# A new order and new start addresses for the SBUF tensors of a hypergraph convolution kernel

**Profiler page.** One profiled execution on the slowest core, in us unless ns is written; L12 is line 12 of the kernel. 1 busy time (PEld: TensorE's weight loads), 2 busy tenths in 40 slices (PEclk: granted clock), 3 DMA queues, 4 the chain that ended last, 5 costly groups with the idle time before them and its releaser, 6 DMA issues.

```text
span 358.6 us, 10695 instructions
## 1 busy us (share of the span) xinstructions
PE 341.0 (95%) x2964; PEld 337.6 (94%) x2964; DVE 319.6 (89%) x1082; ACT 245.1 (68%) x588; POOL 217.8 (61%) x268
## 2 busy tenths in 40 slices
PE   2889999999999999999999999999999999999982
PEld 2779999999999999999999999999999999999971
DVE  4899889999999999999999999999999999999984
ACT  3476566777767767776676777667677776767644
POOL 3766756655676565567657555765665577566430
PEclk9999999999999999999999999999999999999998
DMA  7522221231223112133311212222122222210002
GB/s 243 156 60 62 58 90 63 58 91 59 88 88 88 58 58 88 58 88 88 88 61 56 88 62 84 88 88 65 56 84 70 76 88 88 58 53 6 29 32 88
DMA packets 15262, 27.33 MB, mean 76 GB/s; under 512 B 1649, under 2 KB 2321, under 8 KB 15249
## 3 DMA queue, kind: packets, MB, share of 16 engines
q1 hardware_dynamic: 15248, 27.17, 24.7%
HBM read 18.78 MB, written 8.39 MB: 76 GB/s over the span
## 4 chain that ended last, share of the span: by engine, by line
PE 91%; DVE 5%; ACT 2%; issue 1%; DMA 1%; ACTq 0%; DVEq 0%
PE zr L390 16%; PE ys L416 16%; PE aps L372 9%; PE ys L421 8%; PE zr L395 8%; PE qs L433 8%; PE zr L404 7%; PE aps L355 4%; PE aps L357 4%; PE aps L377 4%; PE qs L438 4%; PE ts L341 2%; DMA adj_in<-in_adj_dram 1%; DVE r_lo L639 1%; DVE hb_lo L719 0%
## 5 line engine op out<-in xcount | busy, mean ns | idle before, releaser
L965 POOL TENSOR_TENSOR hb_hi<-ht,edge_inv 128x512 fp32r<-128x512 f32 x32 | 33.5, 1046 | 75.4 <-DVE edge_inv L706 75.4
L390 PE MATMUL zr<-w_hi,p_hi 128*128 128x256 f32 x256 | 64.9, 278 | 0.8 <-ACT p_hi L872 0.8
L390 PE MATMUL zr<-w_lo,p_hi 128*128 128x256 f32 x256 | 64.8, 277 | 0.0
L988 POOL TENSOR_TENSOR x_lo<-x_in,x_hi 128x512 fp32r<-128x512 f32 x32 | 41.4, 1292 | 36.1 <-ACT x_hi L884 36.1
L416 PE MATMUL ys<-w_hi,r_hi 128*128 128x256 f32 x256 | 62.4, 278 | 0.5 <-ACT r_hi L855 0.5
L416 PE MATMUL ys<-w_lo,r_hi 128*128 128x256 f32 x256 | 62.2, 278 | 0.0
L844 ACT CAST y_hi<-y 128x256 fp32r<-128x256 f32 x64 | 26.0, 407 | 52.0 <-DVE y L658 52.0
L850 ACT ACTIVATE r<-v 128x512 f32<-128x512 f32 x64 | 40.3, 630 | 26.5 <-DVE v L557 26.4
L958 POOL TENSOR_TENSOR y_lo<-y,y_hi 128x256 fp32r<-128x256 f32 x64 | 47.3, 739 | 14.9 <-ACT y_hi L844 13.6
L563 DVE BATCH_NORM_STATS2 st<-r 128x6 f32<-128x512 f32 x64 | 44.2, 691 | 9.9 <-ACT r L850 9.7
L557 DVE SCALAR_TENSOR_TENSOR v<-zr,node_inv,b_all 128x512 f32<-128x512 f32 x64 | 47.6, 745 | 3.2 <-PE zr L395 1.2
(11 more groups left out here) (89 smaller groups left out, 1005.3 us busy)
## 6 DMA issues: line engine op xcount, KB each, us to landing
adj_in<-in_adj_dram SPq DMA_DIRECT2D x32, 256.0 KB, 2.7
x_in<-in_x_dram SPq DMA_DIRECT2D x32, 256.0 KB, 2.6
out_dram<-out_sb SPq DMA_DIRECT2D x32, 256.0 KB, 2.0
w_in<-in_L_gnn_W_dram SPq DMA_DIRECT2D x2, 512.0 KB, 5.5
gamma_all<-in_L_gnn_gamma_dram SPq DMA_DIRECT2D x1, 256.0 KB, 6.0
b_all<-in_L_gnn_b_dram SPq DMA_DIRECT2D x1, 256.0 KB, 8.5
beta_all<-in_L_gnn_beta_dram SPq DMA_DIRECT2D x1, 256.0 KB, 8.7
b_all<-in_L_gnn_b_dram SPq DMA_DIRECT2D x1, 128.0 KB, 7.6
```

What stands on the lines that cost most here:

```text
L390: pe.matmul(z_ps[t][:, cols], p_hi[:, k, at], w[:, k, cols], start=(k == 0 and w is w1_hi), stop=False)
L988: pool.tensor_tensor(x_lo[:, :, :], x_in[j % 2][:, :, :], x_hi[:, :, :].bitcast(F32), ALU.subtract).then_inc(x_lo_done, 1)
```

**Timings so far.**

- median of 3 runs: 361.41 us
- the profiled execution: 360.41 us, span 358.6 us, clock 0.997
- TensorE matmul busy: 341.0 us (95%), 2964 instructions
- VectorE busy: 319.6 us (89%), 1082
- ScalarE busy: 245.1 us (68%), 588
- GpSimd busy: 217.8 us (61%), 268
- DMA: 27.33 MB, mean 76 GB/s
- chain that ended last: PE 91%, DVE 5%, ACT 2%, issue 1%, DMA 1%

**Computes.**

```python
def hypergraph_conv(x, adj, W, b):
    H = (adj != 0).astype(x.dtype)
    w = adj.reshape(N, -1)[:, :C]              # first row of adj
    xw = einsum('ncd,hd->nch', x, W)
    Dn = einsum('nce,ne->nc', H, w);  Dn = where(Dn > 0, 1/Dn, 0)
    Be = H.sum(axis=1);               Be = where(Be > 0, 1/Be, 0)
    m = Be[:, :, None] * einsum('nce,nch->neh', H, xw)
    return Dn[:, :, None] * einsum('nce,neh->nch', H, m) + b

h = relu(hypergraph_conv(x, adj, W1, b1))      # 256 -> 512
h = layer_norm(h, gamma, beta)
y = hypergraph_conv(h, adj, W2, b2)            # 512 -> 256
z = x + (y + x)
out = (z - mean(z)) / sqrt(var(z) + 1e-5)      # over the last axis
```

**Patch.** The SBUF tensors are allocated in another order. `ones` is moved back, and a new tensor `fill` of 96 bytes, which nothing uses, stands where the matmul operands begin. Those follow in one row (weights, A, `ht`, `hb`, x, p, r, y and their low parts), then what the other engines alone work on, then the tensors of the setup and the small ones. The rows of `hb_hi` grow from C + 2 = 258 elements to 2 C = 512 (2 KB), of which the same 258 are read. No instruction, semaphore or transfer is added or removed.

```diff
--- before.py
+++ after.py
@@ -66,61 +66,70 @@
 
         ident = sb("ident", [P, P])
         ident_b = sb("ident_b", [P, P], BF16)
+        eps = sb("eps", [P, 1])
+        fill = sb("fill", [P, 24])
+
+
+        w1_hi = sb("w1_hi", [P, DT, DH], F32R)
+        w1_lo = sb("w1_lo", [P, DT, DH], F32R)
+        w2_hi = sb("w2_hi", [P, HT_, DO], F32R)
+        w2_lo = sb("w2_lo", [P, HT_, DO], F32R)
+        a_hi = [sb(f"a_hi{j}", [P, CT, C], F32R) for j in range(2)]
+        a_lo = [sb(f"a_lo{j}", [P, CT, C], F32R) for j in range(2)]
+        ht = sb("ht", [P, ET, C], F32R)
+        hb_hi = sb("hb_hi", [P, ET, 2 * C], F32R)
+        hb_lo = sb("hb_lo", [P, ET, C], F32R)
+        x_hi = sb("x_hi", [P, CT, DI], F32R)
+        x_lo = sb("x_lo", [P, CT, DI], F32R)
+        p_hi = sb("p_hi", [P, DT, C], F32R)
+        p_lo = sb("p_lo", [P, DT, C], F32R)
+        r = sb("r", [P, CT, DH])
+        r_hi = sb("r_hi", [P, HT_, C], F32R)
+        r_lo = sb("r_lo", [P, HT_, C], F32R)
+        y_hi = sb("y_hi", [P, CT, DO], F32R)
+        y_lo = sb("y_lo", [P, CT, DO], F32R)
+        h = sb("h", [P, CT, C], BF16)
+
+
+        x_in = [sb(f"x_in{j}", [P, CT, DI]) for j in range(2)]
+        adj_in = [sb(f"adj_in{j}", [P, CT, C]) for j in range(2)]
+        res = [sb(f"res{j}", [P, CT, DO]) for j in range(2)]
+        t_sb = [sb(f"t_sb{j}", [P, CT, DO]) for j in range(2)]
+        out_sb = [sb(f"out_sb{j}", [P, CT, DO]) for j in range(2)]
+        x2 = sb("x2", [P, CT, DO])
+        v = sb("v", [P, CT, DH])
+        y = sb("y", [P, CT, DO])
+        b1_all = sb("b1_all", [P, DH])
+        b2_all = sb("b2_all", [P, DO])
+        beta_w2 = sb("beta_w2", [P, DO])
         ones = sb("ones", [P, P])
-        eps = sb("eps", [P, 1])
+        edge_w = sb("edge_w", [P, ET, N, 2], F32R)
+
+
         w1_in = sb("w1_in", [P, HT_, DI])
         w2_in = sb("w2_in", [P, OT, DH])
         gamma_all = sb("gamma_all", [P, DH])
         beta_all = sb("beta_all", [P, DH])
         wrow_in = sb("wrow_in", [N, C])
-        b1_all = sb("b1_all", [P, DH])
-        b2_all = sb("b2_all", [P, DO])
-        edge_w = sb("edge_w", [P, ET, N, 2], F32R)
-        w1_hi = sb("w1_hi", [P, DT, DH], F32R)
-        w1_lo = sb("w1_lo", [P, DT, DH], F32R)
         w2_g = sb("w2_g", [P, OT, DH])
+        w2_c = sb("w2_c", [P, OT, DH])
+        w2_b = sb("w2_b", [P, OT, DH])
+        beta_rep = sb("beta_rep", [P, OT, P])
         w2_part = sb("w2_part", [P, OT, DH // SUMS])
         w2_sum = sb("w2_sum", [P, OT])
         w2_shift = sb("w2_shift", [P, OT])
-        w2_c = sb("w2_c", [P, OT, DH])
-        w2_b = sb("w2_b", [P, OT, DH])
         beta_col = sb("beta_col", [P, OT])
-        beta_rep = sb("beta_rep", [P, OT, P])
-        w2_hi = sb("w2_hi", [P, HT_, DO], F32R)
-        w2_lo = sb("w2_lo", [P, HT_, DO], F32R)
-        beta_w2 = sb("beta_w2", [P, DO])
-
-
-        x_in = [sb(f"x_in{j}", [P, CT, DI]) for j in range(2)]
-        adj_in = [sb(f"adj_in{j}", [P, CT, C]) for j in range(2)]
-        res = [sb(f"res{j}", [P, CT, DO]) for j in range(2)]
-        t_sb = [sb(f"t_sb{j}", [P, CT, DO]) for j in range(2)]
-        out_sb = [sb(f"out_sb{j}", [P, CT, DO]) for j in range(2)]
-        a_hi = [sb(f"a_hi{j}", [P, CT, C], F32R) for j in range(2)]
-        a_lo = [sb(f"a_lo{j}", [P, CT, C], F32R) for j in range(2)]
-        node_inv = [sb(f"node_inv{j}", [P, CT]) for j in range(2)]
-
-
-        h = sb("h", [P, CT, C], BF16)
-        ht = sb("ht", [P, ET, C], F32R)
+
+
         edge_n = sb("edge_n", [P, ET])
         edge_n1 = sb("edge_n1", [P, ET])
         edge_inv = sb("edge_inv", [P, ET])
         edge_inv_hi = sb("edge_inv_hi", [P, ET], F32R)
         edge_inv_lo = sb("edge_inv_lo", [P, ET])
-        hb_hi = sb("hb_hi", [P, ET, C + 2], F32R)
-        hb_lo = sb("hb_lo", [P, ET, C], F32R)
+        node_inv = [sb(f"node_inv{j}", [P, CT]) for j in range(2)]
         node_w = sb("node_w", [P, CT])
         node_w1 = sb("node_w1", [P, CT])
         node_r = sb("node_r", [P, CT])
-        x_hi = sb("x_hi", [P, CT, DI], F32R)
-        x_lo = sb("x_lo", [P, CT, DI], F32R)
-        x2 = sb("x2", [P, CT, DO])
-        p_hi = sb("p_hi", [P, DT, C], F32R)
-        p_lo = sb("p_lo", [P, DT, C], F32R)
-        v = sb("v", [P, CT, DH])
-        r = sb("r", [P, CT, DH])
-
         st = sb("st", [P, 2 * CT, 6])
         mv = sb("mv", [P, 2 * CT, 2])
         sd = sb("sd", [P, 2 * CT])
@@ -130,11 +139,6 @@
         rstd = sb("rstd", [P, 2 * CT])
         shift = sb("shift", [P, CT])
         spare = sb("spare", [P, 3])
-        r_hi = sb("r_hi", [P, HT_, C], F32R)
-        r_lo = sb("r_lo", [P, HT_, C], F32R)
-        y = sb("y", [P, CT, DO])
-        y_hi = sb("y_hi", [P, CT, DO], F32R)
-        y_lo = sb("y_lo", [P, CT, DO], F32R)
 
 
         zr = [bank(f"zr{k}", [P, 512]) for k in range(2)]
@@ -352,7 +356,7 @@
                 for t in range(CT):
                     at = slice(t * P, (t + 1) * P)
                     for k in range(ET):
-                        pe.matmul(aps[:, t, 0:C + 2], ht[:, k, at], hb_hi[:, k, :], start=(k == 0),
+                        pe.matmul(aps[:, t, 0:C + 2], ht[:, k, at], hb_hi[:, k, 0:C + 2], start=(k == 0),
                                   stop=False)
                         ins = pe.matmul(a_ps[:, t, :], ht[:, k, at], hb_lo[:, k, :], start=False,
                                         stop=(k == ET - 1))
```

**After the run.** Slower: a run takes 2.7% more time than it did.

The changed kernel takes 371.25 us (370.65 to 372.31, 6 runs), the kernel before 361.49 us (360.8 to 362.18, 6 runs). The ratio is 1.0274, with a 95% interval of 1.0254 to 1.0295: slower by 2.7%, or 9.8 us.

What follows compares the result with a forecast made beforehand. The prediction took TensorE to bound the kernel and counted on 2 us, a third of the 6 us of an ideal placement, off the kernel before (361.49 us): 359.5 us, between 354 and 363.5.

Steps and rivals of the forecast that it cites:

- What bounds the kernel: Between 60 and 300 us TensorE is busy throughout at clock 1.00; only the pace of single instructions can move.
- Two ways by which addresses might act: On TensorE: how fast it reads its operands, and how often it meets other engines' accesses; not sized separately.
- The sign: Whole kernel: faster expected, 359.5 us; chances 0.45 faster by over 0.5%, 0.38 within 0.5%, 0.17 slower by over 0.5%.
- the gain of 2 us: 256-column matmuls: a third of the 6 us that an ideal placement gives was counted on.
- an ideal placement: All 80 256-column matmuls of a graph at 113.5 ns: 10.17 us instead of 10.36, 6 us over 32 graphs.
- The way to the other side: Operands on the same residue of 1 KB collide more; half of 80 matmuls take 3.5 ns more: 4.5 us, 366 us.
- The floor: 256-column matmuls: best pace seen 0.45 us for 4, near 113 ns; 113.5 ns assumed as the floor.
- The padded rows: The padded tensor is still read 258 columns at a time and written 256; no instruction, wait or transfer added.

**Why the prediction was wrong.**

**The main cause.** The change put every operand of the products on a multiple of 1 KB, and with that the stationary and the moving operand of each matmul on the same residue. With equal residues the matmuls of the three largest products (conv 1, conv 2 and the aggregation of y) started every 120.0 ns, where the layout before, with 64 modulo 128 bytes between the two operands, allowed 114.3 to 115.6 ns. That is 305 ns of the 330 ns by which a graph's 10.41 us grew; 32 graphs make 10.6 us, against 10.4 us between the two profiled spans and 9.8 us between the medians. That the layout of the operands to each other does it is shown from both sides: with small unused tensors in the changed kernel that put the operands of each pair 64 bytes apart, in the same order, the kernel took 358.96 us; with the operands of the kernel before aligned, in its old order and with its short rows, it took 371.27 us, the changed kernel's own time. With all operands 32 bytes off the multiples of 1 KB, but no distance changed, it stayed at 371.22 us. What in the hardware makes the distance matter is not shown: the traces have the starts of loads and matmuls, and no reads. The accesses of the other engines are an unlikely reason: over 20 graphs each of the 480 distances of conv 1 is 119 to 121 ns in the changed kernel and 113 to 114 ns in the one with 64 bytes, while the other engines start and end their instructions all through it. No run took those accesses away.

**What bounds the kernel: right.** The prediction said that only the pace of single matmuls could move, as TensorE was busy for the whole of each stretch. In the changed kernel it is again busy for 60.00 of 60 us, with 515 matmuls in place of 533, and no wait of TensorE came or went that matters. A longer wait of GpSimd (81.9 us against 75.4, for `edge_inv`) goes with the slower TensorE: it was 80.9 us in the kernel before with aligned operands and 73.8 with the operands 64 bytes apart. Two ways by which addresses might act were the author's guess: on how fast TensorE reads, and on how often it meets the accesses of the other engines. The runs show the starts of its matmuls 113.3 to 120.0 ns apart in conv 1, by the addresses of the operands, and neither of the two ways by itself.

**The sign: wrong.** The step that failed is the gain of 2 us: the prediction reckoned that an ideal placement would be worth 6 us and said "I count on a third of it". No product of 256 columns gained; the time rose by 9.8 us. The prediction saw that the paces differed, took the lowest as what the new layout would approach, and did not work out how that layout placed the two operands of one matmul. It needed only the sizes in the diff: all the operands are whole multiples of 1 KB long, so once the first starts on one, all do, and every pair has distance 0; and in the layout before, the small tensors between them had kept the pairs apart by chance.

**The way to the other side: right in kind, too small.** The prediction named just this as the strongest way to be slower, operands of a pair on the same residue of 1 KB, and priced it at 4.5 us, 366 us. That reads collide more often there was its guess at the cause; the runs show the pace alone. It gave any slowdown a chance of 0.17 and let the range end at 363.5 us, below its own price. The term was mis-sized twice: it took half of a graph's 80 matmuls of 256 columns with 3.5 ns each, where 60 of 80 lost 4.4 to 5.7 ns, 305 ns a graph in place of 140. It took as the cost the step seen within the old trace, 114 to 117.5 ns; 120 ns as a steady pace was not in it.

**The floor: about right, its reach not.** 113.5 ns was taken as the best pace, and 6 us as the ideal gain. With the operands 64 bytes apart conv 1 and the aggregation did run at 113.3 ns, but the gain was 2.4 us, as building A and x on A stayed near 118 ns, and the first matmul of x on A, behind the bf16 transposes, still had about 200 ns to itself. The ideal was also worked out from a graph of 10.36 us, 60 us divided by the 533 matmuls seen in a stretch; this counts those cut by its edges as whole, and from start to start a graph took 10.41 us.

**The padded rows: right.** The prediction gave them no cost of their own. Aligned operands with rows of 258 elements took 371.27 us, with rows of 512 elements 371.25.

**What stays open.** Why a product with 64 bytes between its operands runs at 113.3 ns in one place and near 118 in another. In the kernel before, conv 2 has the same operands at the same addresses in every graph, and its matmuls start every 113.3 ns in one graph and every 117.7 in the next, by turns. With conv 1 and the aggregation apart and conv 2 not, the first two ran at 118.0 and 117.6 ns. The pace with which a product is entered may carry on, but not always: in the kernel before, conv 1 begins with 117 to 119 ns, rises to 123 or 124 in every second graph, and is at 113 to 114 after five matmuls at most. What sets it wasn't tried. Nor is it shown what in the hardware makes the distance matter. The distances of whole products tried, modulo 1 KB, are 0, 32, 64, 128, 192 and 256 bytes; those of 0, 128 and 256 gave 119.2 to 120.0 ns in the three largest products, 32 gave 118.2 to 118.3, and only distances of 64 modulo 128 gave 113.3.

**What to carry to other kernels.**

Where TensorE is the bound and each matmul loads new weights, compare the start-to-start distance of its matmuls from place to place; if the same form takes 113 ns here and 120 there, compute the start addresses of the stationary and the moving operand. Aligning all operands to one round number is a layout to distrust: here, 64 bytes (modulo 128) between the two operands of every matmul were worth 12.3 us of 371. But the right distance in one product alone need not bring the best pace: with conv 2 left at 0 bytes, conv 1 and the aggregation at 64 modulo 128 ran at 118 ns and the kernel took 368.98 us. Change the layout of a tuned kernel only with a measurement beside it, since any tensor added or removed between the operands can move the distances.

**What the runs showed of the hardware.**

- The pace of the 256-column fp32r matmuls depended on the distance in bytes between their two operands, though not on it alone. In conv 1: 120.0 ns aligned, 118.2 at 32 bytes, 113.3 at 64 bytes with all products so, 118.0 at 64 bytes with conv 2 aligned. The same instructions took 358.96 us with all operands 64 bytes apart and 371.25 us with equal residues, by the addresses alone.
- The best steady pace of the fp32r products here, with new weights for each matmul, was 113.3 ns (conv 1 and the aggregation with the operands 64 bytes apart, at a granted clock of 1.00). From one 128-column float transpose to the next it was 109 ns, between two bf16 ones 55 to 56 (kernel before).
- The paces repeat to the nanosecond: over ten rounds of the loop of the kernel before, the distance of each of the 184 matmuls of two graphs to the next varies by 1 ns at most. It is therefore no noise that a group shows 0.91 us in one graph and 0.94 in the next, at the same addresses; what makes it alternate is open.
- The transposes are spared: `r` against `ident` went from 96 to 0 bytes (modulo 128), and its 8 matmuls of 128 columns kept their 0.87 us; those of `h` went from 64 to 0 and kept 0.22 us.
- The absolute start did nothing that could be measured: all operands 32 bytes off the multiples of 1 KB took 371.22 us against 371.25.
